# Order of the products and transfers at the turn from gate/up to attention units

### Which function is being tuned?

```python
xn = _layernorm(x, axis=-1)                       # x: 4 x 2048 x 4096
attn = jnp.einsum('bsi,oi->bso', xn, weight) + bias
gate = jax.nn.silu(jnp.einsum('bsd,od->bso', xn, gate_w) * gate_s)   # 11008 outputs
up = jnp.einsum('bsd,od->bso', xn, up_w) * up_s
ffn = jnp.einsum('bsd,od->bso', gate * up, down_w) * down_s
x = x + attn + ffn
```

### What does the change do?

The bottom weights of the first attention unit come in two transfers of half the size. The first is issued after P7 of the last even gate/up unit, ahead of the top weights of the second attention unit; the other is issued where the whole transfer was. P1 of the second attention unit moves up in TensorE's list, to behind B6, where P5 of the first was; the first unit's P5 moves behind B7, and its P6 behind B4. VectorE takes the additions of B5 and B6, and the eviction of the first unit's P1, ahead of `sum1`, and the rest of its work at the turn follows TensorE's new order. Work and bytes stay the same.

```diff
--- before.py
+++ after.py
@@ -55,10 +55,11 @@
 
 
 GL = NGU - 2
-MM_TURN = [(NGU, "P1"), (GL, "B5"), (GL, "B6"), (NGU, "P5"), (GL, "B3"), (GL, "B7"), (NGU, "P6"), (GL, "B4")]
-MM_TURN += [(NGU, p) for p in ORDER[3:]]
+MM_TURN = [(NGU, "P1"), (GL, "B5"), (GL, "B6"), (NGU + 1, "P1"), (GL, "B3"), (GL, "B7"), (NGU, "P5"),
+           (GL, "B4")]
+MM_TURN += [(NGU, p) for p in ORDER[2:]] + [(NGU + 1, p) for p in ORDER[1:]]
 MM_ORDER = (MM_FIRST + [x for g in range(2, NGU, 2) for x in mm_pair(g)] + MM_TURN
-            + [(u, p) for u in range(NGU + 1, NU) for p in ORDER])
+            + [(u, p) for u in range(NGU + 2, NU) for p in ORDER])
 MM = {x: n + 1 for n, x in enumerate(MM_ORDER)}
 
 SM_FIRST = [(0, "As1"), (0, "S1"), (0, "S2"), (0, "S4"), (0, "As2"), (0, "As4"), (1, "S1"), (0, "S3"),
@@ -432,6 +433,11 @@
                     dst = dst.rearrange("p (h q) -> p h q", h=2)[:, :, 0:KC[c] * 128]
                 g.dma_start(dst, src).then_inc((s_top, s_bot)[t][u % 2], 16)
 
+            def w_half(u, h):
+                g.dma_start(quad(u, 1, h, KH),
+                            wt[u - NGU + DTP][:, h * KH:(h + 1) * KH, :].rearrange("p k m -> p (k m)")
+                            ).then_inc(s_bot[u % 2], 16)
+
             for n in range(16):
                 th, gq, kh = n // 8, n % 8 // 2, n % 2
                 if n >= 3:
@@ -466,11 +472,13 @@
 
             g.wait_ge(s_mm, MM[GL, "A3"])
             w_load(NGU, 0)
+            g.wait_ge(s_mm, MM[GL, "P7"])
+            w_half(NGU, 0)
             g.wait_ge(s_mm, MM[GL, "A4"])
             g.wait_ge(s_sum, SM[GL + 1, "S3"])
             w_load(NGU + 1, 0)
             g.wait_ge(s_mm, MM[GL, "D3"])
-            w_load(NGU, 1)
+            w_half(NGU, 1)
             g.wait_ge(s_mm, MM[GL, "D4"])
             w_load(NGU + 1, 1)
             for u in range(NGU + 2, NU):
@@ -674,7 +682,7 @@
                     v.wait_ge(s_w[u % 2][2], 16 * (u // 2 + 1))
                     v.wait_ge(s_w[u % 2][3], 16 * (u // 2 + 1))
                 else:
-                    v.wait_ge(s_bot[u % 2], 16 * ((u - NGU) // 2 + 1))
+                    v.wait_ge(s_bot[u % 2], 16 * ((u - NGU) // 2 + (2 if u % 2 == 0 else 1)))
 
             def top_in(u, h):
                 if u < NGU:
@@ -1079,15 +1087,19 @@
                     addq(GL, "D4")
                     h22(JH - 1)
                     h21(JH - 1)
-                    sum1(u)
                 v.wait_ge(s_mm, MM[u, "P1"])
                 ready(0)
                 v.scalar_tensor_tensor(acb(q, 0), zb(u), top, acb(q, 0), op, ALU.add).then_inc(s_ev, 1)
                 if u == NGU:
                     addq(GL, "B5")
                     addq(GL, "B6")
+                    sum1(u)
+                    addq(GL, "B3")
+                    addq(GL, "B7")
                     sum2(u)
                     sum3(u)
+                    addq(GL, "B4")
+                    h12(JH - 1)
                 if new is not None:
                     form4(new, 0)
 
@@ -1095,8 +1107,6 @@
                 ready(3)
                 v.scalar_tensor_tensor(acb(q, 3), yb(u), bot, acb(q, 3), op, ALU.add).then_inc(s_ev, 1)
                 if u == NGU:
-                    addq(GL, "B3")
-                    addq(GL, "B7")
                     sum4(u)
                 if new is not None:
                     form4(new, 1)
@@ -1106,9 +1116,6 @@
                 v.wait_ge(s_mm, MM[u, "P6"])
                 ready(1)
                 v.scalar_tensor_tensor(acb(q, 1), zb(u), top, acb(q, 1), op, ALU.add).then_inc(s_ev, 1)
-                if u == NGU:
-                    addq(GL, "B4")
-                    h12(JH - 1)
                 if nxt is not None:
                     form5(nxt, 1)
 
```

### What does the profiler show before the change?

One profiled execution on the slowest core, in us unless ns is written; L12 is line 12 of the kernel. 1 busy time (PEld: TensorE's weight loads), 2 busy tenths in 40 slices (PEclk: granted clock), 3 DMA queues, 4 the chain that ended last, 5 costly groups with the idle time before them and its releaser, 6 DMA issues.

```text
span 3553.7 us, 55836 instructions; the slowest of 8 cores (3536.4 to 3553.7 us)
## 1 busy us (share of the span) xinstructions
PE 3462.8 (97%) x19464; PEld 1896.6 (53%) x19464; DVE 2034.0 (57%) x2890; ACT 361.1 (10%) x538; POOL 278.7 (8%) x492
## 2 busy tenths in 40 slices
PE   5699999999999999999999999999999999999999
PEld 1366666666666666666666654444444444444444
DVE  4766666666666666666666654434644454445443
ACT  3111111111111111111111110000000000000000
POOL 1000000000000000000000000000000000000000
PEclk9799999999999999999999999999999999999999
DMA  9356555555556656555555568877899889987885
GB/s 148 62 105 108 106 100 100 106 100 99 102 105 107 107 97 107 107 105 100 100 105 101 99 135 192 196 179 162 207 202 197 178 173 204 203 179 170 185 187 144
DMA packets 186753, 486.00 MB, mean 137 GB/s; under 512 B 16496, under 2 KB 52848, under 8 KB 180848
## 3 DMA queue, kind: packets, MB, share of 16 engines
q0 software_dynamic: 88704, 312.51, 53.4%
q1 hardware_dynamic: 64368, 109.09, 10.0%
q10 hardware_dynamic: 33408, 60.83, 4.9%
HBM read 709.90 MB, written 84.93 MB: 224 GB/s over the span
## 4 chain that ended last, share of the span: by engine, by line
PE 94%; DMA 4%; DVE 2%; issue 1%; DVEq 0%; POOL 0%; POOLq 0%; SPq 0%
PE ps L514 71%; PE ps L520 22%; DMA mem<-xf 2%; DMA mem<-dw 1%; DMA mem<-up 0%; DMA xsc<-mem 0%; DMA mem<-wt 0%; DVE mem L691 0%; DVE mem L944 0%; DVE mem L803 0%; DVE mem L1046 0%; DVE mem L717 0%; DVE mem L934 0%; DVE mem L867 0%; DVE mem L1075 0%
## 5 line engine op out<-in xcount | busy, mean ns | idle before, releaser
L514 PE MATMUL ps<-mem 128*128 128x512 f16 x12112 | 2681.8, 380 | 32.5 <-DVE mem L691 22.5
L514 PEld LDWEIGHTS ps<-mem 128*128 128x128 f16 x12112 | 1185.3, 98 | 1400.1 <-issue 50.2
L520 PE MATMUL ps<-mem 128*128 128x256 f16 x7224 | 856.9, 273 | 28.1 <-DVE mem L744 13.7
L520 PEld LDWEIGHTS ps<-mem 128*128 128x128 f16 x7224 | 699.9, 98 | 203.4 <-issue 53.4
L867 DVE TENSOR_TENSOR mem<-ps,mem 128x256 f32<-128x256 f32 x903 | 376.9, 422 | 423.0 <-PE ps L520 414.1
L691 DVE TENSOR_TENSOR mem<-mem 128x2048 f16<-128x2048 f16 (+2 forms) x150 | 177.7, 1185 | 78.8 <-DMA mem<-gp 47.7
L1075 DVE SCALAR_TENSOR_TENSOR mem<-ps,scl_sb,mem 128x512 f32<-128x512 f32 x144 | 108.0, 750 | 168.3 <-PE ps L514 166.3
L421 POOL DMA_DIRECT2D mem<-gp x172 | 91.1, 530 | 1358.7 <-PE ps L520 693.8
L706 DVE TENSOR_TENSOR mem<-mem 128x2048 f16<-128x2048 f16 (+2 forms) x150 | 177.4, 1183 | 10.7 <-DVE mem L691 10.5
L697 DVE TENSOR_TENSOR mem<-mem 128x2048 f16<-128x2048 f16 (+2 forms) x150 | 177.6, 1184 | 7.1 <-DVE mem L691 0.5
L1193 ACT ACTIVATE mem<-mem,scl_sb 128x512 f32<-128x512 f32 x172 | 124.2, 722 | 354.8 <-DVE mem L867 313.2
(11 more groups left out here) (59 smaller groups left out, 777.0 us busy)
## 6 DMA issues: line engine op xcount, KB each, us to landing
mem<-gp POOLq DMA_DIRECT2D x172, 512.0 KB, 5.4
mem<-up POOLq DMA_DIRECT2D x172, 512.0 KB, 6.7
mem<-dw POOLq DMA_DIRECT2D x64, 896.0 KB, 10.8
yac<-mem ACTq DMA_DIRECT2D x168, 256.0 KB, 8.2
mem<-yac SPq DMA_DIRECT2D x168, 256.0 KB, 8.2
mem<-wt POOLq DMA_DIRECT2D x32, 1024.0 KB, 11.0
mem<-dw POOLq DMA_DIRECT2D x32, 960.0 KB, 12.6
hfd<-mem SPq DMA_DIRECT2D x43, 512.0 KB, 3.3
```

The source lines that it names most:

```text
L514: i = t.matmul(out, lhs(k), form(k), start=(start and k == 0), stop=(k == n - 1), skip_group_check=True)
L520: i = t.matmul(out[:, 0:256], w[:, o + k * 128:o + (k + 1) * 128], x(k), start=(start and k == 0), stop=(k == 7), skip_group_check=True)
```

### How long did it take before?

| what | value |
|---|---|
| time, median of 3 runs | 3558.34 us |
| time of the profiled execution | 3555.22 us |
| its span, slowest core (core 4) | 3553.7 us |
| spans of the eight cores | 3536.4 to 3553.7 us |
| TensorE busy | 3462.8 us (97%) |
| VectorE busy | 2034.0 us (57%) |
| chain that ended last | TensorE 94%, DMA 4%, VectorE 2% |
| granted clock of core 4, mean | 0.991 |
| granted clock of core 4, 2105 to 2110, 2110 to 2115, 2115 to 2120, 2120 to 2125 us | 1.00, 0.52, 0.50, 0.95 |
| TensorE busy in those four stretches of 5 us | 2.70, 0.00, 4.73, 5.00 us |
| busy share of the DMA engines there | 1.02, 1.00, 0.96, 0.05 |

### What was expected?

The prediction took TensorE, busy for 97% of the span, to bound the kernel. Removing 7.57 us idle and 2.7 us of lost clock gave 3558.3 - 10.3 = 3548.0 us; it predicted 3548.5 us, range 3543 to 3556.

### Faster or slower?

Run time stayed within half a per cent, down by 0.33%.

The changed kernel takes 3544.95 us (median of 7 runs, 3544.01 to 4121.63), the kernel before 3558.34 us (median of 7, 3553.79 to 4081.99). The ratio is 0.9967, with a 95% interval of 0.9956 to 0.9979: 11.7 us less (3558.34 x 0.0033), and by the interval 7.5 to 15.7 us. In part of the executions, whatever the kernel, the cores of one half of the chip (0 to 3 or 4 to 7), or of both, are granted a lower clock; ratios leave such executions out, and the experiments give beside them the slowest core of each half that kept its clock ("slowest core of a half"). The executions that the ratio counts have medians of 3544.62 us (5, changed) and 3556.41 us (5, before).

A forecast was written before the change was run, and what follows sets the result against it.

The forecast's parts named there:

- TensorE would be kept busy while the weights land: At the turn, P1 of the second attention unit (3.45 us) and B3 and B7 (1.75 us) run ahead of P5.
- the half transfer would land in 6 to 9 us: The half issued at 2100.25 us lands in 6 to 9 us; sum1 done at 2107.5 to 2110.5, P5 reached about 2112.8.
- the clock would stay up: At P5 of the first attention unit, the fall to half the granted clock goes with the idle time: 2.7 us.
- the sum: Whole kernel: 3558.3 us before, less 10.3 us at the turn, gives 3548.0 us.
- 10.3 us: At the turn, 7.57 us of TensorE idle time before P5 plus 2.7 us of P5 at half clock.
- cores with a smaller gap: Cores whose TensorE idles less at the turn were said to gain some 8 us.
- The way to the other side: Early half crowds both units' top weights; P1 of either waits 10 us or more, clock halved: about 3562 us.

### Why was the prediction right, and where it was off?

**The cause, shown.** The gain is one wait of TensorE and the half clock behind it. Before, the first attention unit's P5 waited 5.6 to 7.6 us on all eight cores for the last byte of its bottom weights and for sum1, and then took 5.00 to 6.16 us instead of 3.62. With the old order and the old transfers, but sum1 fed from weights that had landed, both went away, and on one chip that kernel took 3547.14 us, the changed one 3546.78 and the kernel before 3557.0 us; the slowest core of a half of the chip (median) took 3544.5, 3545.1 and 3553.3 us.

**That TensorE would be kept busy while the weights land** held. The changed kernel puts P1 of the second unit and two small products (3.45 + 1.75 us) ahead of P5, and TensorE runs without a gap from P1 to the end of B4, in 14.72 or 14.73 us on every core. P1 of the second unit found its weights there, if only just: on the slowest core they landed 1.3 us before it started (issued at 2093.89 us, 14.6 us to landing, P1 at 2109.81).

**That the half transfer would land in 6 to 9 us**, with sum1 done two to five microseconds ahead of P5, was a little too short. It took 8.2 to 9.4 us on the eight cores in the first profile of the changed kernel, and up to 10.5 us in the second, on another chip. The estimate also left out the 0.6 us between the landing and the start of sum1 (2113.19 to 2113.79 before the change). So sum1 ended 1.7 to 2.8 us before P5, 1.9 on the slowest core (2113.08 to 2115.01), and only 0.5 us before it on one core of the second profile. The margin was enough. The DMA engines were full there (shares 0.99 to 1.08), and half the bytes took about three quarters of the time of the whole, which had been 10.9 to 12.9 us. The Trainium skill, "DMA: Bandwidth & Descriptors", section "Queues, rings and completion order", says that each DMA engine takes turns between the queues that have work for it; the trace agrees so far that from 2098 to 2112 us of the slowest core GpSimd's queue took 81% of the engines' time and SyncE's 22%. That this sharing is what made the half slow is not shown.

**That the clock would stay up** held: 1.00 through the turn, where it had been 0.52 and 0.50 for two stretches of 5 us. The two levels are 2.4 and 1.2 GHz. The Trainium skill, "TensorE: Matmul & The Clock Gate", section "What's actually happening", says that the lower one is the default and activity lifts it. The trace of the kernel before agrees, since the clock fell in the idle stretch (1.00 to 2110 us, 0.50 from 2111 on) and came back while P5 ran. After shorter waits it fell only when TensorE was at work again, as the last section shows.

**The two halves of the change** were not told apart in the sum, and they aren't equal. The split transfer alone leaves 2.3 to 4.2 us of wait and the half clock, and takes 3.0 us off the slowest core of a half. The reorder alone leaves 0 to 1.4 us of wait on four cores and 0.2 to 2.5 us on the four others, and no fall of the clock, and takes 8.6 us off it. Their effects don't add up: once P5 waits for little enough, the clock isn't lost either.

**The size is where the sum was off.** It took 10.3 us from the slowest core of the profile before. The other seven cores lose 8.0 to 8.4 us at the turn (22.75 to 23.13 us against 14.72), and that is what the change removes on a typical core: when both kernels ran again on another chip, the slowest core of a half fell by 8.2 us (3553.3 to 3545.1). The prediction named the 8 us, but for cores with a smaller gap, as if they didn't set the time. The first measurement was 11.7 us, with an interval of 7.5 to 15.7, and 3544.95 us instead of the forecast 3548.5. That 10.3 lies nearer to it than 8.2 does is luck. The base was off too: the sum started at 3558.3 us, while the executions that the ratio counts have a median of 3556.41 us, and those 1.9 us are over half of the miss of 3.55 us.

**What the sum left out** is the profiled slowest core's lead over its like. Three other cores started the turn within 1.2 us of it and ended at 3547.2 to 3547.8 us; it ended at 3553.7. Of these some 6 us, 2 are its longer turn. Another 3 to 4 are waits in the down units: 3.9 us in all, against 0.4 to 1.1 on those three, and after the longest of them (3.26 us) the clock was low again, with 9 matmuls in 3.58 us instead of 1.94 (9 x 0.216). These waits follow transfers of down weights that landed late (one took 17.52 us). They come and go between profiles of the same work: the slowest core of the changed kernel's first profile had 1.6 us of them, of its profile on the other chip 4.3 us. Whether they make up the gap between 11.7 and 8.2 us is not shown; on the other chip the gain needs none of them.

**The way to the other side**, that the early half would hold up the top weights until P1 waits, was seen in its first step only. The top weights of the second unit did take longer, 14.6 us to landing against 11.1 on core 2, but TensorE waits for nothing at the turn on any core. It had 1.3 us to spare there.

### What carries over to other kernels?

When the engine that sets the time waits once for a transfer, first look for ready work of its own that can go ahead of the waiting product: 5.2 us of it left 0 to 2.5 us of waits of 5.6 to 7.6 us here, while halving the last transfer left 2.3 to 4.2 us, with the DMA engines full. Count the clock lost behind the wait with the wait itself, and expect to keep paying it while the wait is still long: from the turn on, every wait of 2.6 us or more cost it here, and none of 2.1 us or less did. Take the saving from several cores, not from the slowest one of one profile, which may be slowest for another reason as well.

### What was not expected of the hardware?

The clock lost behind a wait hardly depended on how long the wait was, down to a point. With the split transfer alone, on core 4, TensorE idled for 2.33 us and P5 then took 5.30 us:

```profile
2096.51 1.91 PE L527 MATMUL ps<-mem 128*128 128x256 f16 x16
2100.75 5.30 PE L521 MATMUL ps<-mem 128*128 128x512 f16 x16 [2.33 <-DVE mem L698]
```

Its granted clock was full while it idled and low only after it had started again. P5 starts at 2100.75 us; the third to fifth rows are finer cuts of the same stretch:

```profile
2095.00:2100.00 5.00, 3.42 (x24) 2.15 (x22) 0.93 (x2) 0.00 (x0) 0.00 (x0) 1.00 1.04 167
2100.00:2105.00 5.00, 4.25 (x13) 1.68 (x14) 4.09 (x6) 0.00 (x0) 0.00 (x0) 0.69 0.97 175
2098.50:2100.50 2.00, 0.00 (x0) 0.00 (x0) 1.23 (x2) 0.00 (x0) 0.00 (x0) 1.00 1.11 179
2101.00:2101.50 0.50, 0.50 (x4) 0.25 (x3) 0.50 (x3) 0.00 (x0) 0.00 (x0) 1.00 1.10 197
2102.00:2104.00 2.00, 2.00 (x6) 0.73 (x5) 2.00 (x2) 0.00 (x0) 0.00 (x0) 0.50 1.05 177
```

So 2.3 us of idle time cost 1.7 us of clock (5.30 - 3.62), where 7.6 us cost 2.5 (6.16 - 3.62) and 1.4 us, in the kernel with the reorder alone, cost none. Over all cores of the kernel before and of the one with the split alone, the loss was 1.4 to 2.7 us for waits of 2.3 to 7.6 us, and the longest waits don't have the largest losses: 6.78 us cost 1.4 (5.00 - 3.62), 4.10 us cost 2.7 (6.35 - 3.62). The single waits in the down units give the same picture. Behind the six waits of 1.27 to 1.89 us the granted clock stayed at 1.00; behind waits of 2.59, 3.15, 3.26 and 3.38 us it fell to 0.50. No sharp limit shows between the two groups: in the kernel with the reorder alone a wait of 2.49 us before P5 cost nothing (3.61 us on core 5), while the 2.33 us above did.

The second thing is the time of a 512 KB transfer: 8.2 to 9.4 us at the turn of the changed kernel, where the median of the gate weights' transfers of that size is 5.4 us in both kernels. The up weights' transfers, of the same size, have 6.7 us before and 7.4 us after.
